# Graph-attention and relation layers on one core: the loop weights' mean taken on GpSimd, the last two groups' results in buffers of their own, and another order of stages

**Trace summary.** One profiled execution on the slowest core, in us unless ns is written; L12 is line 12 of the kernel. 1 busy time (PEld: TensorE's weight loads), 2 busy tenths in 40 slices (PEclk: granted clock), 3 DMA queues, 4 the chain that ended last, 5 costly groups with the idle time before them and its releaser, 6 DMA issues.

```text
span 106.1 us, 2745 instructions
## 1 busy us (share of the span) xinstructions
PE 96.3 (91%) x682; PEld 88.1 (83%) x682; DVE 94.7 (89%) x380; ACT 86.9 (82%) x217; POOL 74.0 (70%) x130
## 2 busy tenths in 40 slices
PE   6997996999999999999999999999999999799600
PEld 6965796899999999999999999999989999678300
DVE  0189999999999899999999999999998999898990
ACT  5257889899999999999798989999699879798200
POOL 5025657367355999899999995989998881857560
PEclk9999999999999999999999999999999999999995
DMA  2999999999997319805630306030303030331625
GB/s 57 311 397 364 388 346 302 367 331 349 347 343 201 120 52 284 256 4 135 165 104 0 99 3 180 24 99 0 90 9 99 9 105 0 99 93 44 166 59 142
DMA packets 22530, 17.36 MB, mean 164 GB/s; under 512 B 1265, under 2 KB 18418, under 8 KB 22514
## 3 DMA queue, kind: packets, MB, share of 16 engines
q1 hardware_dynamic: 22370, 17.18, 53.1%
q10 hardware_dynamic: 144, 0.00, 0.1%
HBM read 12.98 MB, written 4.19 MB: 162 GB/s over the span
## 4 chain that ended last, share of the span: by engine, by line
PE 72%; DVE 13%; DMA 4%; issue 4%; POOL 2%; ACT 1%; SPq 1%; DVEq 0%; POOLq 0%; ACTq 0%
PE p_hg L1201 23%; PE p_o L1172 13%; PE p_ag L1221 11%; PE p_e L1142 10%; PE p_ut L1161 6%; PE p_yt L1188 6%; DMA inputs<-x_t 4%; DVE nscore L1007 3%; PE p_e L1145 2%; DVE out_s L1080 2%; POOL rs L817 2%; DVE rel L989 1%; DVE res L1063 1%; DVE st L1099 1%; DVE res L1022 1%
## 5 line engine op out<-in xcount | busy, mean ns | idle before, releaser
L1201 PE MATMUL p_hg<-w_both,y_t 128*128 128x256 f32 x128 | 30.5, 380 | 0.0
L1201 PEld LDWEIGHTS p_hg<-w_both,y_t 128*128 128x128 f32 x128 | 23.1, 190 | 2.5
L898 ACT ACTIVATE prob<-nscore,nmax 128x128 f32<-128x128 f32 x64 | 20.2, 394 | 0.6 <-DVE nmax L1007 0.4
L817 POOL TENSOR_TENSOR rs<-rs,minus_half 128x8 f32<-128x8 f32 x12 | 20.2, 1686 | 0.0
L1022 DVE SCALAR_TENSOR_TENSOR res<-p_o,rz,inputs 128x128 f32<-128x128 f32 x64 | 18.0, 344 | 1.0 <-ACT y L915 0.3
L1172 PE MATMUL p_o<-inputs,prob_t 128*128 128x129 f32 x128 | 17.0, 275 | 0.1
L1221 PE MATMUL p_ag<-vals,mask 128*128 128x128 f32 x116 | 15.5, 276 | 1.0 <-ACT mask L874 0.7
L1172 PEld LDWEIGHTS p_o<-inputs,prob_t 128*128 128x128 f32 x128 | 15.9, 191 | 0.5 <-issue 0.3
L1221 PEld LDWEIGHTS p_ag<-vals,mask 128*128 128x128 f32 x116 | 14.5, 191 | 1.7 <-ACT mask L874 0.9
L1142 PE MATMUL p_e<-inputs,xat 128*128 128x128 f32 x104 | 13.9, 276 | 0.8 <-DVE nmax L1007 0.8
L1142 PEld LDWEIGHTS p_e<-inputs,xat 128*128 128x128 f32 x104 | 12.9, 192 | 1.2 <-DVE nmax L1007 1.0
(11 more groups left out here) (97 smaller groups left out, 170.8 us busy)
## 6 DMA issues: line engine op xcount, KB each, us to landing
inputs<-x_t SPq DMA_DIRECT2D x16, 256.0 KB, 5.3
inputs<-adj_rows SPq DMA_DIRECT2D x16, 256.0 KB, 5.5
inputs<-x SPq DMA_DIRECT2D x16, 256.0 KB, 6.5
out<-out_s SPq DMA_DIRECT2D x14, 256.0 KB, 2.4
out<-out_s SPq DMA_DIRECT2D x4, 128.0 KB, 1.9
w_rows<-w SPq DMA_DIRECT2D x1, 128.0 KB, 2.9
wg_s<-wg_t SPq DMA_DIRECT2D x1, 128.0 KB, 4.1
w_rows<-w SPq DMA_DIRECT2D x1, 64.0 KB, 4.4
```

The costliest lines, as they stand in the source:

```text
L817: nc.gpsimd.tensor_tensor(rs[:, k, 1], rs[:, k, 0], minus_half[:], ALU.pow).then_inc(rstd1_done, 1)
L898: nc.scalar.activation(prob[:, k, i], nscore[:, k, i], ACT.Exp, scale=-1.0, bias=nmax[:, k, i:i + 1]).then_inc(exp_done, 1)
L1201: last = nc.tensor.matmul(p_hg[:, 2 * h + i], y_t[:, g % 2, part(g, h)][:, i], w_both[:], start=True, stop=True)
```

**Starting point.**

| what | before |
|---|---|
| median of 3 executions | 108.2 us (108.18 to 108.44) |
| profiled execution, its own time | 107.89 us |
| span of the profiled execution | 106.1 us |
| TensorE matmul busy | 96.3 us (91%) |
| VectorE busy | 94.7 us (89%) |
| ScalarE busy | 86.9 us (82%) |
| GpSimd busy | 74.0 us (70%) |
| share of the last-ended chain on TensorE | 72% |

**Computes.**

```python
# layer 0: attention over the neighbours
e = leaky_relu(einsum('bid,bjd->bij', h * a_0[:, 0], h), 0.2)
alpha = softmax(where(adj == 1, e, -9e15), axis=-1)
x = layernorm(x + einsum('bij,bjd->bid', alpha, h))        # h is x
# layer 1: gated sum over the neighbours (what remains for a 0/1 adjacency)
hh = x @ W_loop.T
g = hh @ Wg_loop.T
vals = (hh + b_loop) * sigmoid(g + bg_loop)
x = layernorm(x + relu(einsum('bnm,bmd->bnd', (adj_t == 1), vals)))
```

**Patch.**

`prepare_w` moves from VectorE (three instructions) to GpSimd (a tree of seven additions, a scaling and a subtraction), and `mix_weights` stands later in TensorE's list, behind `attend:1`. The adjacency block for groups 2 and 3 is turned into `absent` in two parts. Groups 14 and 15 get their own places for the sums, statistics and results, in buffers that are free by then (`xat`), so that their stages no longer wait for the results or stores of groups 12 and 13. Of the finishing work, all four graphs of group 13 and three of the eight graphs of groups 14 and 15 go to ScalarE. The lists of stages of all engines are reordered. The diff is cut to its core.

```diff
@@ -28,7 +28,7 @@
-ABSENT_BLOCKS = [4] * 2 + [8] * 7
+ABSENT_BLOCKS = [4] * 4 + [8] * 6
...
@@ -38,65 +38,66 @@
-OUT_BY = ["pppp"] * 10 + ["vvss"] * 4 + ["vvvv"] * 2
+OUT_BY = ["pppp"] * 10 + ["vvss"] * 3 + ["ssss"] + ["vsvs", "vsvv"]
     "tensor": """
-        products:0 products:1 turn_probs:0 products:2 mix_weights:0 turn_probs:1 attend:0 products:3 products:4
-        turn_probs:2 attend:1 products:5 turn_probs:3 attend:2 turn_y:0 products:6 gates:0 attend:3 turn_probs:4
...
-        products:15 sums:9 turn_probs:14 gates:10 turn_y:11 turn_probs:15 attend:14 sums:10 turn_y:12 gates:11
-        attend:15 turn_y:13 gates:12 sums:11 gates:13 sums:12 turn_y:14 sums:13 gates_h0:14 gates_h1:14 turn_y:15
-        sums_h0:14 gates_h0:15 sums_h1:14 gates_h1:15 sums_h0:15 sums_h1:15
+        products:0 products:1 turn_probs:0 products:2 turn_probs:1 attend:0 products:3 turn_probs:2 products:4
+        attend:1 mix_weights:0 products:5 turn_probs:3 turn_y:0 attend:2 turn_probs:4 gates:0 attend:3 sums:0 turn_y:1
...
+        turn_probs:14 sums:9 turn_y:11 gates:10 attend:14 turn_probs:15 sums:10 turn_y:12 gates:11 attend:15 sums:11
+        gates:12 turn_y:13 sums:12 gates:13 turn_y:14 sums:13 gates_h0:14 gates_h1:14 turn_y:15 sums_h0:14 gates_h0:15
+        sums_h1:14 gates_h1:15 sums_h0:15 sums_h1:15
...
     "scalar": """
-        absent:0 absent:1 exp:0 absent:2 exp:1 exp:2 absent:4 mask:0 relu_s:4 evac_weights:0 exp:3 absent:6 relu_s:5
...
-        turned_y:12 y_s:13 tanhs:11 mask:12 turned_y:13 tanhs:12 finish_s:10 y_s:14 tanhs:13 mask:14 turned_y:14
-        finish_s:11 y_s:15 tanhs_h0:14 tanhs_h1:14 turned_y:15 finish_s:12 tanhs_h0:15 finish_s:13 tanhs_h1:15
+        absent:0 absent:1 exp:0 absent:2 exp:1 mask:0 absent:3 exp:2 mask:2 absent:4 relu_s:4 exp:3 exp:4
...
+        tanhs:10 turned_y:11 mask:12 turned_probs_s:15 y_s:13 tanhs:11 turned_y:12 mask:14 tanhs:12 turned_y:13
+        finish_s:10 y_s:14 tanhs:13 turned_y:14 finish_s:11 y_s:15 tanhs_h0:14 tanhs_h1:14 turned_y:15 finish_s:12
+        tanhs_h0:15 tanhs_h1:15 finish_s:13 finish_s_h0:14 finish_s_h1:14 finish_s_h0:15
...
     "vector": """
-        weigh_v:0 weigh_v:1 relu_v:0 scores:0 relu_v:1 scores:1 turned_probs_v:0 prepare_w:0 relu_v:2 scores:2
-        turned_probs_v:1 residual1:0 relu_v:3 stats1:0 scores:3 scores:4 turned_probs_v:2 residual1:1 y_v:0 scores:5
...
-        stats2:11 y_v:14 finish_v:10 values:13 residual2:12 finish_v:11 y_v:15 stats2:12 residual2:13 stats2:13
-        values_h0:14 values_h1:14 finish_v:12 residual2_h0:14 stats2_h0:14 finish_v:13 values_h0:15 residual2_h1:14
-        values_h1:15 stats2_h1:14 residual2_h0:15 stats2_h0:15 residual2_h1:15 stats2_h1:15 finish_v_h0:14
-        finish_v_h1:14 finish_v_h0:15 finish_v_h1:15
+        weigh_v:0 weigh_v:1 relu_v:0 scores:0 relu_v:1 scores:1 turned_probs_v:0 relu_v:2 turned_probs_v:1 scores:2
+        residual1:0 relu_v:3 turned_probs_v:2 scores:3 stats1:0 scores:4 residual1:1 y_v:0 stats1:1 scores:5
...
+        stats2:11 finish_v:10 y_v:14 residual2:12 values:13 finish_v:11 stats2:12 residual2:13 y_v:15 values_h0:14
+        stats2:13 values_h1:14 residual2_h0:14 stats2_h0:14 finish_v:12 residual2_h1:14 values_h0:15 stats2_h1:14
+        values_h1:15 residual2_h0:15 stats2_h0:15 residual2_h1:15 finish_v_h0:14 stats2_h1:15 finish_v_h1:14
+        finish_v_h0:15 finish_v_h1:15
...
     "gpsimd": """
-        weigh_p:2 weigh_p:3 weigh_p:4 weigh_p:5 weigh_p:6 norm1:0 y_p:0 weigh_p:7 norm1:1 y_p:1 norm1:2 norm1:3 y_p:2
...
+        weigh_p:2 weigh_p:3 weigh_p:4 prepare_w:0 weigh_p:5 norm1:0 y_p:0 norm1:1 weigh_p:6 weigh_p:7 y_p:1 norm1:2
...
     "sync": """
-        load_scores:0 load_scores:1 load_scores:2 load_scores:3 load_weights:0 load_values:0 load_scores:4
...
+        load_scores:0 load_scores:1 load_scores:2 load_values:0 load_scores:3 load_scores:4 load_weights:0
...
+        late_st = sb("late_st", [P, 2, G, 3])
+        late_rs = sb("late_rs", [P, 2, 2, G])
+        late_shift = sb("late_shift", [P, 2, G])
...
         def groups_of(stage):
             by = stage[-1]
+            if stage[:-3] == "finish_s":
+                return [g for g in SPLIT if "s" in OUT_BY[g][half(int(stage[-1]))]]
...
+        def late(g):
+
+            return SPLIT.index(g)
+
+        def late_res(g):
+
+            return xat[:, late(g)]
+
+        def late_out(g):
+
+            return xat[:, 2 + late(g)]
...
             def store_half(g, h):
-                sp.wait_ge(out_by_v, out_made("v", g - 1) + 2 * h + 2)
-                sp.dma_start(out_v[:, graphs(g)][:, half(h)], out_s[:, g % 2, half(h)]).then_inc(stored[g % 2], 16)
+                for by, made_by in (("v", out_by_v), ("s", out_by_s)):
+                    if by in OUT_BY[g][half(h)]:
+                        sp.wait_ge(made_by, out_made(by, g - 1) + OUT_BY[g][0:2 * h + 2].count(by))
+                sp.dma_start(out_v[:, graphs(g)][:, half(h)], late_out(g)[:, half(h)]).then_inc(stored[g % 2], 16)
...
+            def prepare_w(g):
+                pool.wait_ge(w_loaded, 16 * 2)
+                n = P // 2
+                nc.gpsimd.tensor_tensor(w_sum[:, 0:n], w_rows[:, LOOP, 0:n], w_rows[:, LOOP, n:], ALU.add)\
+                    .then_inc(w_step, 1)
+                for step in range(1, 7):
+                    n //= 2
+                    pool.wait_ge(w_step, step)
+                    nc.gpsimd.tensor_tensor(w_sum[:, 0:n], w_sum[:, 0:n], w_sum[:, n:2 * n], ALU.add)\
+                        .then_inc(w_step, 1)
+                pool.wait_ge(w_step, 7)
+                nc.gpsimd.tensor_scalar(w_mean[:], w_sum[:, 0:1], 1.0 / P, None, ALU.mult).then_inc(w_step, 1)
+                pool.wait_ge(w_step, 8)
+                nc.gpsimd.tensor_scalar(w_mid[:], w_rows[:, LOOP], w_mean[:], None, ALU.subtract)\
+                    .then_inc(w_step, 1)
...
             def norm2_half(g, h):
-                k = g % 2
+                k = late(g)
                 pool.wait_ge(st2_done, START[g] // 2 + h + 1)
-                all_out(pool, g - 2)
-                nc.gpsimd.tensor_scalar(rs2[:, k, 0, half(h)], st2[:, k, half(h), 2], 1.0 / P, EPS, ALU.mult, ALU.add)\
+                nc.gpsimd.tensor_scalar(late_rs[:, k, 0, half(h)], late_st[:, k, half(h), 2], 1.0 / P, EPS, ALU.mult, ALU.add)\
                     .then_inc(var2_done, 1)
                 pool.wait_ge(var2_done, normed_half(g, h))
-                nc.gpsimd.tensor_tensor(rs2[:, k, 1, half(h)], rs2[:, k, 0, half(h)], minus_half[:, half(h)],
+                nc.gpsimd.tensor_tensor(late_rs[:, k, 1, half(h)], late_rs[:, k, 0, half(h)], minus_half[:, half(h)],
                                         ALU.pow).then_inc(rstd2_done, 1)
...
+            def finish_s_half(g, h):
+                k, shifts = late(g), out_made("s", g) - out_made("s", SPLIT[0] - 1)
+                if h == 0 and "s" in OUT_BY[g][half(1)]:
+                    shifts -= 1
+                act.wait_ge(late_shift_done, shifts)
+                act.wait_ge(rstd2_done, normed_half(g, h))
+                act.wait_ge(r2_done, summed(g, h))
+                for i in range(2 * h, 2 * h + 2):
+                    if OUT_BY[g][i] == "s":
+                        nc.scalar.activation(late_out(g)[:, i], late_res(g)[:, i], ACT.Identity, scale=late_rs[:, k, 1, i:i + 1],
+                                             bias=late_shift[:, k, i:i + 1]).then_inc(out_by_s, 1)
...
-            def prepare_w(g):
-                dve.wait_ge(w_loaded, 16 * 2)
-                nc.vector.bn_stats(w_stats[:], w_rows[:, LOOP]).then_inc(w_step, 1)
-                dve.wait_ge(w_step, 1)
-                nc.vector.bn_aggr(w_mean[:], w_stats[:]).then_inc(w_step, 1)
-                dve.wait_ge(w_step, 2)
-                nc.vector.tensor_scalar(w_mid[:], w_rows[:, LOOP], w_mean[:, 0:1], None, ALU.subtract)\
-                    .then_inc(w_step, 1)
...
             def residual2_half(g, h):
-                k = g % 2
-                all_out(dve, g - 2)
+                k = late(g)
+                dve.wait_ge(e_done, n_groups)
                 all_y(dve, g)
                 dve.wait_ge(ag_done[h], made(h, g))
-                nc.vector.scalar_tensor_tensor(out=res2[:, k, half(h)], in0=sums_bank(g, h), scalar=0.0,
+                nc.vector.scalar_tensor_tensor(out=late_res(g)[:, half(h)], in0=sums_bank(g, h), scalar=0.0,
                                                in1=y[:, g % 4, half(h)], op0=ALU.max, op1=ALU.add).then_inc(r2_done, 1)
 
             def finish_half(g, h):
-                k = g % 2
+                k = late(g)
                 dve.wait_ge(rstd2_done, normed_half(g, h))
                 dve.wait_ge(st2_done, START[g] // 2 + h + 1)
-                dve.wait_ge(stored[k], 16 * (g // 2))
                 for i in range(2 * h, 2 * h + 2):
-                    nc.vector.scalar_tensor_tensor(out=out_s[:, k, i], in0=res2[:, k, i], scalar=st2[:, k, i, 1:2],
```

(107 more changed lines are left out.)

2 lines of the change are left out of this document (removed).

**Predicted.** TensorE was taken to set the pace between 18 and 88 us, VectorE at the start. From 108.2 us, 0.4 won at the start, 0.7 won at the end and 0.2 lost in the middle gave 107.3 us, range 106.3 to 108.7.

**After the run.** Faster: a run takes 0.69% less time than it did.

| | before | after |
|---|---|---|
| median of all executions side by side | 108.45 us (12) | 107.52 us (12) |
| ratio after / before, 95% interval | | 0.9931 (0.9902 to 0.9961) |
| profiled execution, its own time | 107.89 us | 107.57 us |
| span of the profiled execution | 106.1 us | 105.8 us |
| TensorE, VectorE busy | 96.3, 94.7 us | 97.1, 93.5 us |

The change makes the kernel faster by 0.7% (0.4 to 1.0%), about 0.75 us of 108.45. Executions in which the chip was disturbed are left out of the ratio, but not of the medians.

What follows compares the result with a forecast made beforehand.

Steps and rivals of the forecast that it cites:

- 0.4 us won at the start: Start, where VectorE sets the pace: centring and mixing leave its path; estimated 0.4 us won, between 0.15 and 0.98.
- 0.7 won at the end: End: TensorE's idle times before the sums of group 13 and first half of group 14 mostly vanish, 0.7 us won.
- 0.2 lost in the middle: Between 18 and 88 us: new order charged 0.2 us, as VectorE has only 0.93 us of slack in thirty.
- one more copy of turned probabilities: Start: an extra copy ahead of the scores TensorE waited for, 0.60 us, set against the centring's 0.75 us.
- TensorE's pause of 0.83 us: Start: TensorE's wait for scores before the product at 17.91 us; the mixing falls there, behind the second attend.
- the split of the absence block: Start: said to let group 2's scores start earlier; no separate size given.
- these 1.02 us: End: TensorE idle 0.71 us before the sums of group 13 and 0.31 before group 14's first half; 0.7 counted won.
- almost nothing: End: ScalarE's share of finishing hardly helps, as last results need GpSimd's last power and VectorE handled earlier ones meanwhile.
- The last power: End: GpSimd's last power, over at 102.75 us, was said to be needed by the last results.
- the way to a slower kernel: GpSimd's nine dependent steps delay its next weighing and norms; kernel takes 109.0 us; chance of slower 0.20.

**Why the prediction was right.**

The forecast was 107.3 us, faster; measured were 107.52 us and a ratio of 0.9931. The way and the size were right in total, and that is in part luck. The three terms were 0.4 us won at the start, 0.7 won at the end and 0.2 lost in the middle, 0.9 in all; the traces show 0.61, 0.13 and 0.07, 0.67 in all. The start won more than was said and the middle cost less, and that made up for part of an end that won little. One statement was wrong besides.

**The main cause.** The kernel is faster because TensorE reaches its unbroken stretch earlier. From the first turned probabilities to the first point at which both orders have done the same TensorE work it takes 13.50 us before and 12.89 us after, 0.61 us of the 0.69 us by which the trace is shorter from there on. The two numbers repeat in other kernels: 13.51 us with the old start and the new end, 12.88 to 12.89 us in three others with the new start. Two parts of the change were undone singly, and each is needed. With the centring of the weights put back on VectorE the stretch took 13.28 us and the ratio was 0.9969. With the split absence block made whole again it took 14.19 us and the ratio was 1.0070. The two losses together, 0.39 and 1.30 us, exceed the gain of 0.61, so they are no shares of it. What the later place of the mixing brings was not tested by itself. And the start pays only with the order that follows it: a kernel with the new start and the old order behind it had the same 12.89 us, but took 1.41 us more than the kernel before in the stretches from there to the last sums, and its ratio was 1.0114.

**The start, forecast at 0.4 us, was 0.61 us.** The forecast took the weights' centring (0.75 us) from VectorE, charged one more copy of turned probabilities (0.60 us) ahead of the scores of group 4, and put the mixing of the weights into TensorE's pause of 0.83 us before the product of group 5. That VectorE was the brake was right, and the pause went. But the product of group 5 starts only 0.14 us earlier, counted from the first turned probabilities: 10.01 us instead of 10.15. TensorE now waits 0.85 us for ScalarE's absence block of groups 4 and 5 before the attend of group 1, and the mixing behind that attend keeps it busy up to the product. The other 0.47 us are won behind it. Before, the attend of group 2 waited about 0.3 us for VectorE's residual of group 1; that residual now ends 10.82 us behind the first turned probabilities instead of 11.96, and the wait is gone. The forecast left this wait out. What remains is matmuls that follow each other more closely. The forecast named the split of the absence block as a help and gave it no price. In this order it is worth 1.30 us: the whole block would wait for the adjacency of group 3, whose load the new order issues 0.57 us later (4.59 us instead of 4.02). How much of the 1.30 us comes from that later load was not separated.

**The end, forecast at 0.7 us, was about 0.13 us.** The forecast took two waits of TensorE before, 0.71 us ahead of the sums of group 13 for ScalarE's mask and 0.31 us ahead of the first half of group 14. This is the step that failed: "I count 0.7 of these 1.02 us as won". From the attend of group 15 to the last sums TensorE took 15.36 us before and 15.31 us after. The first wait did go and the second shrank to about 0.1 us, but waits for the tanh and the values of groups 12 and 13 took their place (0.31 us before the sums of group 12, and sums of group 13 that took 1.43 us instead of 1.05), since between the gates and the sums of a group now stands only a turn of 0.44 us. The error was to add up idle time before single instructions, without asking which wait would be next. A kernel with the old start and the new order behind it measured 1.0018 (0.9970 to 1.0067). Whether more work between gates and sums would shorten the new waits stays open.

**ScalarE's share was said to bring "almost nothing"; that was wrong.** With the results split between VectorE and ScalarE as before, the kernel took 0.34 us longer to the last sums, because VectorE's two results of group 13 delay the values of group 15, and 0.19 us longer behind them, because two results instead of one stand ahead of the last statistics. The last power does bound the end, as was said: the last result ends 0.64 us behind it without the share and 0.66 us with it. But the power itself waits for VectorE, and that was left out. That the end wins so little even so (0.13 us, where the share gives 0.53) means that the rest of the end's rearrangement costs about 0.4 us; which of its parts does was not separated. By the times alone the share is not settled: 0.9961 (0.9922 to 1.0001) without it.

**The middle, charged with 0.2 us, cost 0.07 us** (62.97 to 63.04 us): TensorE stayed busy throughout. GpSimd's 3.1 us of centring, feared as the way to a slower kernel, starved nothing: its next weighing was needed only at 18.16 us and was over at 16.27.

**What to carry to other kernels.**

Where one engine is saturated in the middle, measure a change of order by stretches between points at which the same work is done. Here that took out a difference of 0.4 us in when the first loads landed, more than half of the gain, and the same stretch repeated within 0.01 us in four traces. Before idle time is counted as won, look for the wait that ended next behind it. And treat the lists of several engines as one thing. ScalarE's mask of the last groups was moved up together with TensorE's sums of group 11, which it waits for; with the sums alone put back in TensorE's list, the last stretch up to the last sums took 20.00 us instead of 15.31. Of these 4.69 us TensorE idled for 2.35, and then ran its next gates at a granted clock of 0.50, in 3.61 us instead of 1.89: the slow matmuls cost another 1.72 us.

**What the runs showed of the hardware.**

The first loads land at different times with the same issues. In the kernel after the second weighing on VectorE began at 5.68 us, in the kernel without ScalarE's share at 6.81 us, although the load it waits for was issued at 1.67 and 1.68 us:

```profile
5.68 0.49 DVE L1022 TENSOR_SCALAR xat<-inputs,a_col 128x512 f32<-128x512 f32 x1 [0.86 <-DMA inputs<-x_t]
```

```profile
6.81 0.49 DVE L1022 TENSOR_SCALAR xat<-inputs,a_col 128x512 f32<-128x512 f32 x1 [2.08 <-DMA inputs<-x_t]
```

Over the eight traces the first turned probabilities began between 7.76 and 8.95 us, a wider spread than the whole gain. "DMA: Bandwidth & Descriptors" of the Trainium skill, section "Latency and other measured facts", gives HBM access 0.2 us on average and 2 us at high load. The 1.1 us between these two starts lies between the two figures; no run shows that the access latency is its cause.

TensorE's clock fell once in the midst of its work, in the kernel with the sums of group 11 put back: matmuls ended at about 88.3 us, TensorE then idled for 2.35 us, and from 90.6 to 93.0 us the granted clock was 0.50, back at 1.00 from 94.1 on. In the kernel after, whose waits at the end are below 0.4 us each, it was 1.00 over the whole of 84 to 96 us.
